# Causal scores: masking after the exponential on GpSimd in place of mask matmuls before it

## The edit

The two mask matmuls of each head leave the scores. After the exponential of a pair, GpSimd sets the places whose key comes after the query to zero, in the diagonal blocks of both heads at once (128x512), and the values wait for this instead of the exponential. The masks of the row maximum stay. GpSimd does it at the place of the step f0 to f3 in the schedule. To keep within the number of semaphores, three of the others are merged into existing ones; their waits stay, through the helper `then`, which waits for the instruction that it is given.

```
                         mm(o[:, 0:SEQ], fstack["fk"][b][0:99, head, 0:P], fstack["fq"][b][0:99, head, :],
-                           start=True, stop=False)
-                        mm(o[:, 0:P], ident16, mask_k, start=False, stop=True)
-                        mm(o[:, SEQ:SEQ + P], fstack["fk"][b][0:99, head, P:SEQ], fstack["fq"][b][0:99, head, P:SEQ],
-                           start=True, stop=False)
-                        last = mm(o[:, SEQ:SEQ + P], ident16, mask_k, start=False, stop=True)
+                           start=True, stop=True)
+                        last = mm(o[:, SEQ:SEQ + P], fstack["fk"][b][0:99, head, P:SEQ],
+                                  fstack["fq"][b][0:99, head, P:SEQ], start=True, stop=True)
                     last.then_inc(s["fs_ps"], 1)
...
-                pe.wait_ge(s["fp"], q + 2)
+                pe.wait_ge(s["past"], q + 2)
...
-                silu(sg[n % NG][:, :], sg[n % NG][:, :], ps[:, 0:SEQ]).then_inc(s["gated"], 1)
-                dve.wait_ge(s["gated"], n + 1)
+                then(silu(sg[n % NG][:, :], sg[n % NG][:, :], ps[:, 0:SEQ]))
...
+            def past(b, n):
+                for i in range(2):
+                    q = 8 * b + 2 * n + i
+                    pool.wait_ge(s["fp"], q + 1)
+                    blocks = probs(f"f{n}", b, i)[:, :, :].rearrange("p a (k n) -> p a k n", k=2)[:, :, :, 0:P]
+                    gp.affine_select(blocks, blocks, [[0, 2], [0, 2], [1, P]], ALU.is_ge, 0.0, base=0,
+                                     channel_multiplier=-1).then_inc(s["past"], 1)
...
+                     **{f"f{n}": lambda b, n=n: past(b, n) for n in range(4)}, "ra": router}
```

More of the change, by code:

```diff
@@ L96 @@
 WORK = {
-    "l1b": [("xnT", 1, 0, "l1c")], "dta": [("dt_raw", 1, 0, "dta")],
+    "l1b": [("xnT", 1, 0, "l1c")], "dta": [("dt_abs", 1, 0, "dta")],
     **{f"inx{i}": [("taps", 6, 2 * i + 1, f"inx{i}")] for i in range(3)},
@@ L1075, in dt @@
                 S = sp[b]
[L1076 to L1080, removed]
+                then(vec.tensor_tensor(S[:, 0, :].rearrange("p (t h) -> p t h", t=T),
+                                       work("dta", b)[:, 0:T * NHM].rearrange("p (t h) -> p t h", t=T),
+                                       dt_bias[:, :].unsqueeze(1).to_broadcast([P, T, NHM]), ALU.add))
                 vec.scalar_tensor_tensor(out=S[:, 1, :], in0=S[:, 0, :], scalar=-1.0, in1=S[:, 0, :], op0=ALU.mult,
@@ L1448, in _ @@
             gp = nc.gpsimd
-            gp.memset(power[:, :], -0.5).then_inc(s["power"], 1)
-            pool.wait_ge(s["power"], 1)
+            gp.memset(power[:, :], -0.5).then_inc(s["shifted"], 1)
+            pool.wait_ge(s["shifted"], 1)
             for i in range(NST):
@@ L1462, in _ @@
             gp.memset(fvals[0][:, :, :, AD:AD + 1], 1.0).then_inc(s["pool_init"], 1)
-            shifted = [0]
+            shifted = [1]
             def inv_sqrt(dst, src):
@@ L1545, in _ @@
                      **{f"{kind}_f": lambda b, kind=kind: difference(kind, b, 0) for kind in KIND},
-                     **{f"{kind}_m": lambda b, kind=kind: difference(kind, b, 1) for kind in KIND}, "ra": router}
+                     **{f"{kind}_m": lambda b, kind=kind: difference(kind, b, 1) for kind in KIND}, **{f"f{n}": lambda b, n=n: past(b, n) for n in range(4)}, "ra": router}
             for step, b in SCHEDULE:
```

## The program it belongs to

```
scores = jnp.einsum('bqhd,bkhd->bhqk', q, k) * scale
causal = jnp.tril(jnp.ones((s, s), dtype=bool))
scores = jnp.where(causal[None, None], scores, jnp.finfo(scores.dtype).min)
probs = jax.nn.softmax(scores, axis=-1)
out = jnp.einsum('bhqk,bkhd->bqhd', probs, v).reshape(b, s, H)
```

## The kernel as it stood

| | |
|---|---|
| times, 3 runs | 507.99, 511.16 and 1323.09 us, median 511.16 |
| profiled execution | 504.83 us, span 503.0 us |
| mean granted clock of TensorE | 0.949 |
| TensorE (PE) busy | 404.4 us, 80% |
| VectorE (DVE) busy | 288.7 us, 57% |
| ScalarE (ACT) busy | 203.0 us, 40% |
| GpSimd (POOL) busy | 114.7 us, 23% |
| chain that ended last | PE 51%, DVE 16%, issue 16%, ACT 8%, POOL 7% |

### Profiler output for the unedited kernel

One profiled execution on the slowest core, in us unless ns is written; L12 is line 12 of the kernel. 1 busy time (PEld: TensorE's weight loads), 2 busy tenths in 40 slices (PEclk: granted clock), 3 DMA queues, 4 the chain that ended last, 5 costly groups with the idle time before them and its releaser, 6 DMA issues.

```text
span 503.0 us, 7946 instructions
## 1 busy us (share of the span) xinstructions
PE 404.4 (80%) x2916; PEld 288.6 (57%) x2916; DVE 288.7 (57%) x791; ACT 203.0 (40%) x315; POOL 114.7 (23%) x135
## 2 busy tenths in 40 slices
PE   1877697586897979986699799989599598897896
PEld 1653474232575745644366476768464387684685
DVE  1378437733496775344467668658360556871675
ACT  1352326375242646663486563112558221024110
POOL 6053223500162132203500054130200133000100
PEclk9989888889799999995899999998799999999999
DMA  8903100503045013032560032430320006100000
GB/s 291 401 14 70 16 22 21 106 1 64 1 102 108 3 38 73 20 63 60 100 124 1 5 67 38 96 83 1 91 29 2 0 12 151 48 3 3 0 21 22
DMA packets 20789, 29.81 MB, mean 59 GB/s; under 512 B 2384, under 2 KB 18064, under 8 KB 19088
## 3 DMA queue, kind: packets, MB, share of 16 engines
q1 hardware_dynamic: 20752, 29.31, 24.3%
HBM read 21.86 MB, written 7.34 MB: 58 GB/s over the span
## 4 chain that ended last, share of the span: by engine, by line
PE 51%; DVE 16%; issue 16%; ACT 8%; POOL 7%; DMA 0%; SPq 0%; DVEq 0%; ACTq 0%; POOLq 0%
PE pair L785 5%; PE pair L801 4%; PE last_bank L785 4%; DVE conv L1108 4%; PE outs L621 3%; ACT probs L920 2%; PE pair L602 2%; PE pair L548 2%; PE pair L656 2%; PE pair L500 2%; PE pair L461 2%; PE last_bank L461 1%; DVE fmx L1313 1%; PE pair L438 1%; PE pair L692 1%
## 5 line engine op out<-in xcount | busy, mean ns | idle before, releaser
L920 ACT ACTIVATE probs<-pair 128x1024 f32<-128x1024 f32 x64 | 61.2, 1029 | 19.6 <-PE pair L602 19.3
L785 PE MATMUL pair<-hT,w_experts 128*128 128x256 f32 x168 | 41.4, 392 | 0.9 <-DVE x L1248 0.9
L621 PE MATMUL outs<-probs,xvals 128*32 128x256 f32 x512 | 36.1, 401 | 4.3 <-ACT probs L920 4.3
L1468 POOL TENSOR_SCALAR rstd<-mv 128x2 f32<-128x2 f32 x16 | 3.9, 243 | 153.4 <-DVE mv L1051 88.5
L785 PEld LDWEIGHTS pair<-hT,w_experts 128*128 128x128 f32 x168 | 32.3, 197 | 6.4 <-DVE x L1248 1.2
L602 PE MATMUL pair<-stack_xq,stack_xk 48*128 48x256 bf16 x256 | 23.1, 284 | 12.7 <-issue 7.9
L1313 DVE TENSOR_REDUCE fmx<-pair 128x4 f32<-128x1024 f32 (+1 forms) x24 | 28.1, 1219 | 8.9 <-PE pair L694 8.7
L1416 DVE SCALAR_TENSOR_TENSOR x<-pair,gates,x 128x256 f32<-128x256 f32 x52 | 22.7, 479 | 16.4 <-PE pair L801 16.2
L940 ACT ACTIVATE probs<-pair 128x768 f32<-128x768 f32 x32 | 24.3, 810 | 18.4 <-PE pair L721 18.4
L801 PE MATMUL pair<-w_experts,sg 128*128 128x256 f32 x120 | 30.7, 381 | 0.0
L953 ACT ACTIVATE sg<-pair 128x256 f32<-128x256 f32 x21 | 8.0, 383 | 54.3 <-PE pair L785 54.3
(11 more groups left out here) (294 smaller groups left out, 944.4 us busy)
## 6 DMA issues: line engine op xcount, KB each, us to landing
w_experts<-pack_experts SPq DMA_DIRECT2D x1, 3072.0 KB, 16.0
scratch_xk<-parts_xk SPq DMA_DIRECT2D x12, 128.0 KB, 1.8
stack_xk<-scratch_xk SPq DMA_DIRECT2D x8, 192.0 KB
scratch_xq<-parts_xq SPq DMA_DIRECT2D x12, 128.0 KB, 1.8
stack_xq<-scratch_xq SPq DMA_DIRECT2D x8, 192.0 KB
scratch_fk<-parts_xk SPq DMA_DIRECT2D x12, 128.0 KB, 1.8
stack_fk<-scratch_fk SPq DMA_DIRECT2D x4, 384.0 KB, 4.5
scratch_fq<-parts_xq SPq DMA_DIRECT2D x12, 128.0 KB, 5.1
```

The lines of the kernel that those rows point to most:

```text
L621: last = mm(o[32 * j:32 * j + 32, :], xvals[b][:, kt, head, :], probs(f"x{n}", b, j // 2)[:, j % 2, kt * SEQ:(kt + 1) * SEQ], start=i == 0 ...
L785: last = mm(work(f"e{e}", b, 0)[:, g * SEQ:(g + 1) * SEQ], gate_up[:, e, k, g, :], hT[b][:, k, :], start=k == 0, stop=k == KD - 1)
L920: run(probs(f"x{n}", b, i)[:, :, :].rearrange("p a n -> p (a n)"), pair(f"x{n}", b, i)[:, :], ACT.Exp, scale=float(XD) ** -0.5).then_inc(s ...
```

## Measured

The edit cost 1.7% of the run time.

The changed kernel took 521.34 us in the median of 4 runs (514.96 to 527.12), the kernel before 509.58 us. The ratio is 1.0171, with a 95% interval of 1.0102 to 1.024. In a later comparison it was 1.022 (1.0122 to 1.0317), with medians of 522.09 us and 508.54 us. The change makes the kernel slower, by about 2%; the intervals exclude no change, and whether the loss is a little under or over 2% isn't settled. Some executions of either kernel ran at a lower granted clock for all of their length, and the ratios leave these out while the medians don't.

A forecast was written before the change was run, and what follows sets the result against it. TensorE was taken as the limit over the whole span, busy 80%, with a TensorE-ScalarE ring in each batch's causal stage. -5 + 2.5 + 1 + 1 gave about -0.5 us, so 509.5 us, range 501 to 518.

The forecast's parts named there:

- The sum: Whole kernel: -5 + 2.5 + 1 + 1, about -0.5 us, no change; chance of within 2% 0.64.
- Minus 5 us for the mask matmuls: TensorE's scores: 128 mask matmuls go, about 7.4 us of issue, of which 5 us was counted as real.
- The distance of two starts, 0.06 us: TensorE: mask matmul starting at 293.85, next matmul at 293.91; priced 128 mask matmuls at about 7.4 us.
- The discount from 7.4 to 5 us: TensorE's mask matmuls: part of their 7.4 us falls where TensorE waits anyway, so 5 us counts.
- The length of a select: GpSimd: 32 selects of 128x512, priced by the nearest same-size operation at 1.16 us, some 37 us.
- 2.5 us late in batch 1: Batch 1: selects of both groups stand ahead of R product and rstd, delaying the transposes about 2.5 us.
- the transposes that the prediction names: Batch 1, TensorE at 296.02 us: said to be fed by R product and rstd; already waited 0.30 us.
- 1 us in batch 2, 1 us in batch 3: Batch 2: a difference must follow the selects, 1 us after slack; batch 3: only the last group shows, 1 us.
- The way to the other side: Selects take 2 us or more, every batch's ring and GpSimd's queue lengthen: 523 us; slower by over 2%: 0.22.

## Looking back

### Why the prediction was wrong

The prediction was 509.5 us in a range of 501 to 518, no change; measured were 521.34 us, ratio 1.0171 (1.0102 to 1.024), and in a second comparison 1.022 (1.0122 to 1.0317). Two of the first four executions, 514.96 and 516.56 us, lie in the range, but the interval excludes no change.

The main cause is the place of the selects in GpSimd's in-order queue at two dense spots, made worse by the clock that TensorE loses when it then stands still. With the selects left out the kernel took 508.75 us beside 507.12 us, a ratio of 0.9986 (0.9939 to 1.0033). With each select replaced by an operation of about the same length on a tile of its own, which nobody waits for, the ratio was 1.0198 (1.0156 to 1.0241): time in the queue is enough. With the same selects and the same waits for them, and only GpSimd's list put in another order, the ratio to the kernel before was 1.0098 (1.0046 to 1.0149) where the changed kernel beside it had 1.022. A first other order, which left selects of batch 1 behind a difference and an R product, had 1.0154.

The sum had 4.5 us for the selects (2.5 in batch 1, 1 each in batches 2 and 3) and took off 5 us for the mask matmuls. The selects cost two to three times as much: added to the kernel before with its mask matmuls in place they gave 1.0298 (1.0242 to 1.0354), some 15 us, and against the kernel with neither (0.9986) the changed one is 1.9 to 2.3% slower, 9 to 12 us.

Point by point:

- **"Minus 5 us for the mask matmuls": not there without the selects.** The distance of two starts, 0.06 us, was read rightly (128 times that is 7.7 us; the prediction has 7.4). Without masks and without selects the kernel wasn't faster: 0.9986, and the interval allows a gain of 3 us at most. In the causal stage of batch 0 TensorE's wait for VectorE's dtxd grew from 0.23 to 0.71 us and its wait for yg from 1.28 to 1.52 us, and the stage took 10.68 us as before. The discount from 7.4 to 5 us was a guess about how much is hidden; in this stage all of it was. Beside the selects the matmuls may be worth 4 to 6 us (1.0298 with them, 1.0171 and 1.022 without), but the intervals hardly separate these, so that the term stays open there.
- **The length of a select: oversized.** It was bounded by a two-input operation of the same size, 1.16 us, some 37 us in all; it took 0.68 us, 21.4 us in all. So the selects were shorter than reckoned and still cost more: their place has to be priced, not their length alone. The Trainium skill, "GPSIMD Engine Reference", section 3.1 ("Elementwise — side-by-side cycle accounting"), gives about 2.6 cycles for an element of a two-input tensor_tensor and about 1.8 at best for a tight loop, with 769 ns measured for 512 elements. The trace agrees in the order, 0.68 us for the select with its one input and 1.15 us for a difference of two, and the select is still below that figure.
- **Batch 0 had no term in the sum: this failed.** The R product of batch 2 ran at 177.32 us, before the exponentials ended, and comes after the first selects in the list. It now starts at 181.35 us and holds up a difference, a cast and yg, and TensorE waits 2.97 us where it waited 1.28. The stage went from 10.68 to 13.56 us: 1.4 us until the matmul that needs yg starts, and 1.5 us behind it, at the lower clock. With R and the second difference put ahead of selects in GpSimd's list it was 10.68 us again. The prediction also had nothing for what GpSimd does to VectorE: the cast beside the late R product took 1.78 us where it took 0.43, and the one beside a select 0.84 us for 0.43.
- **"2.5 us late in batch 1": right for the operation, too small for the stage.** The first scores of batch 1 to the rstd that the sum had behind the selects took 6.35 us before and 8.72 us in the changed kernel, 2.4 us later. (The R product, 2.8 us later, doesn't feed the transposes that the prediction names; the rstd does.) But the stage up to the first scores of batch 2 went from 72.6 to 77.6 us, and without selects it is 74.2 us, so that the selects are about 3.5 us of it. The sum hadn't the selects behind a difference that itself waits for VectorE, which made the values wait 2.86 us, nor the clock behind that wait.
- **"1 us in batch 2, 1 us in batch 3": not to be seen.** From its first scores to the last group of batch 2 the changed kernel took 14.3 us and the one without selects 14.2; from the first scores of batch 3 to the end 55.0 against 54.4 us. This 0.6 us is less than the 2.1 us by which the stretch ahead of all selects differs from trace to trace.
- **The clock wasn't in the sum: this failed.** After the 2.97 us standstill the granted clock was 0.50 (1.2 GHz) and four matmuls took 2.69 us instead of 1.88. After the one of 2.86 us it was 0.50 for over 8 us. The mean over the traced execution was 0.922, against 0.949 before; not all of that is the change's, since the kernel before had 0.928 to 0.949 in the executions that the experiments' ratios go by, and the changed one is at 0.82 from 154 to 156 us, ahead of the first select, where the one before is at 1.00. The Trainium skill, "TensorE: Matmul & The Clock Gate", section "What's actually happening", says that the throttled state is the default and activity releases it, and names two states, of 1.2 and 2.4 GHz; this trace agrees in the two levels, with stretches of 1.00 and of 0.50 and other values only where a stretch holds a change. A wait on this path can be paid again after it ends.
- **The way to the other side was named, but its price was wrong.** It took selects of 2 us or more for 523 us; selects of 0.68 us were enough for 521.34.

What stays open: the reordered kernel is still about 1% slower than the one before, though its two stages are as short as without selects. A kernel in which GpSimd only waited for the exponentials, with a trace like that without selects in these stages, was at 1.009 (1.0042 to 1.0139) too. How much of this last 1%, and of the loss as a whole, is the clock wasn't separated.

### What to carry to other kernels

A work item that is moved to an idle engine must be priced by its place in that engine's list, in both directions: what stands behind it and is wanted early, and what it stands behind. Take the busy share (23% here) as no answer, list the engine's operations around each place in order of time, and mark those that ran before the moved item can start; each of these will be late. And count work taken from the busiest engine only where it makes something else start earlier: if the next thing that the engine does is wait for another one, the saving turns into a longer wait.

### What the runs showed of the hardware that was not expected

A select of 128x512 in float32 takes 680 ns on GpSimd, where a subtraction of two operands of that size takes 1.15 us and a power of 128x2 about as long as the select, 0.70 us. Operations of 2 and of 512 elements in a partition thus hold up GpSimd's list alike.

A cast of 128x512 from float32 to bfloat16 on VectorE takes 0.43 us, but 1.78 us beside the R product (128x1024) on GpSimd, and 2.05 and 0.73 us where it overlapped that product for longer and for less; in all three it ended 0.28 to 0.29 us after the product did. Beside a select the same kind of cast took 0.84 us, and 0.43 us beside a power of 128x2. Why isn't shown; that a GpSimd operation can hold up one on VectorE without any wait in the program is.

A standstill of TensorE of 2.97 us was followed by a granted clock of 0.50 for 2 us and of 0.64 for the next 2, and one of 2.86 us by over 8 us at 0.50, with TensorE busy for 9.09 of the 10 us from 294. Around the second of them the kernel before stayed at 1.00, with no wait above 0.52 us between 291 and 297 us. The length of one wait doesn't tell it by itself: without selects a wait of 1.05 us, up to 292.91 us, was followed by a granted clock of 0.50 from 294 to 296 us, while in the reordered kernel one of 1.50 us, up to 295.81 us, was followed by 1.00.
